# Adding x by identity products, with identity and mask made on GpSimd, in a decoder layer on eight cores

## The diff under test

- x is no longer loaded by tokens. Eight full-precision products of x_t with the identity (residual) add x into the PSUM bank of the o projection, and ScalarE copies the sum out (keep_z). x_t therefore has a buffer of its own, and its load is cut in two.
- GpSimd makes the identity and the rounded mask (memset and affine_select); only the rotary table is still loaded.
- Eight of the roundings of weights (8, 14, 17, 22, 23, 24, 28, 31) and one of x go from ScalarE to VectorE. The means of ct, three of the four scalings of the softmax (0, 1 and 3), two of the four copies of q and k (1 and 2) and the copy into z1 are on ScalarE.
- Context tiles 0, 1 and 2 are loaded later.
- The last 1/std is a square root on ScalarE and a reciprocal on VectorE; ScalarE readies the root's table ahead of it, and writes its half of the output in one instruction.
- The orders of TensorE, ScalarE and VectorE are new, the order of the feed-forward products above all.

```diff
-LAST_CHUNK = (2, 4, 10, 14, 17, 23, 26, 31,)
...
+LAST_CHUNK = (3, 7, 8, 15, 19, 23, 27, 31,)
...
-        x_in_sb, v_at, z_at = tile("x_in_sb", [S, D]), place(4 * D), place(4 * D)
-        x_t, z1 = at("x_t", [P, KT, S], z_at), at("z1", [S, D], z_at)
+        x_t, z1, v_at = tile("x_t", [P, KT, S]), tile("z1", [S, D]), place(4 * D)
...
-            sp.dma_start(x_t[:, :, :], x_feat).then_inc(x_t_in, 16)
-            load_w(*range(0, 9))
+            load_x(0)
+            load_w(*range(0, 2))
+            load_x(1)
+            load_w(*range(2, 7))
+            sp.dma_start(turn[:, :], rotary).then_inc(turn_in, 16)
+            load_w(*range(7, 28))
             load_ct(0)
-            sp.dma_start(tables[:, :, :], rotary_causal).then_inc(tables_in, 16)
-            load_w(*range(9, 24))
             load_ct(1)
-            load_w(*range(24, 26))
-            load_ct(2)
-            load_w(*range(26, 32))
+            load_w(*range(28, 32))
             load_cf(0)
             load_cf(1)
-            sp.dma_start(x_in_sb[:, :], x_tok).then_inc(x_in, 16)
-            load_w(*range(32, 34))
+            load_ct(2)
+            load_w(*range(32, 35))
             load_low()
-            load_w(*range(34, 40))
+            load_w(*range(35, 40))
...
+            def residual(n):
+                g = STAGES.index("o0") + n
+                need(qk_steps[g - 4], QK_MIXED)
+                need(ident_set)
+                need(x_t_in[n], 16)
+                for k in range(GROUP * n, GROUP * n + GROUP):
+                    last = pe.matmul(ACC[g][0:S, (k - GROUP * n) * P:(k - GROUP * n + 1) * P], x_t[:, k, :], ident[:, :],
+                                     start=f"res{n}" in OPENS and k == GROUP * n,
+                                     stop=f"res{n}" in CLOSES and k == GROUP * n + GROUP - 1)
+                last.then_inc(residual_added[n], 1)
...
                 need(z_steps[1], Z_SET)
+                need(z_steps[0], Z_ROUNDED)
+                need(cf_steps[0], CF_ROUNDED)
...
             turn_qk(2)
+            residual(0)
+            turn_prob(1)
             native(18)
-            turn_prob(0)
             turn_qk(3)
-            turn_prob(1)
             high(19)
             mask_scores(1)
+            turn_prob(0)
+            score(1)
+            high(16)
+            high(20)
             low(16)
-            score(1)
-            high(20)
+            residual(1)
+            low(17)
+            high(17)
+            low(19)
+            native(21)
             low(20)
...
+            high(24)
             head_out(1)
             low(25)
-            high(28)
             low(24)
-            high(24)
-            high(29)
+            high(25)
             low(27)
             low(26)
+            high(26)
+            high(28)
+            high(27)
+            high(29)
+            high(30)
+            turn_z(0)
+            low(30)
             low(29)
-            high(27)
+            low(28)
             high(31)
-            high(26)
-            high(30)
-            low(30)
-            low(28)
-            turn_z(0)
             low(31)
             cscore_high(0)
             turn_z(1)
             cscore_low(0)
+            turn_means()
             cscore_high(1)
             turn_z_mean()
             cscore_low(1)
             correct()
             keep_warm()
             keep_warm()
+            keep_warm()
             turn_cp()
-            keep_warm()
             mix(0, "a")
             mix(0, "b")
+            mix(0, "d")
             mix(0, "c")
-            mix(0, "d")
+            mix(1, "d")
             mix(1, "c")
+            mix(1, "a")
             mix(1, "b")
             turn_z2(0)
...
+            add_low("f0")
+            ffn("fb", "lh", 2)
             ffn("f0", "lh", 2)
-            ffn("f0", "hl", 1)
-            ffn("fb", "hl", 0)
-            ffn("f0", "lh", 0)
-            ffn("fb", "hl", 3)
-            ffn("fa", "hl", 2)
-            ffn("fb", "hl", 2)
-            ffn("fa", "hl", 3)
-            low_rank()
+            add_low("fa")
+            add_low("fb")
             ffn("fb", "lh", 1)
             ffn("fb", "lh", 0)
-            add_deviation()
-            ffn("fb", "lh", 2)
-            ffn("f0", "lh", 3)
-            ffn("f0", "hh", 2)
+            ffn("fa", "lh", 0)
             ffn("fa", "lh", 1)
-            add_low("fb")
-            ffn("f0", "hh", 3)
-            add_low("f0")
-            ffn("fa", "lh", 2)
-            ffn("f0", "lh", 1)
-            ffn("fa", "hh", 2)
-            add_low("fa")
-            ffn("fb", "lh", 3)
-            ffn("fa", "lh", 3)
...
+            def set_y():
+                act.wait_ge(ln_steps[2], BACK_SET)
+                act.activation(y[:, half(0)], FFN["f0"], ACT.Identity, bias=ln[2][:, 4:5],
+                               scale=ln[2][:, 3:4]).then_inc(y_set[0], 1)
+
+            def spread():
+                act.wait_ge(ln_steps[2], LN_AGGR)
+                act.wait_ge(eps_set, 1)
+                act.activation(ln[2][:, 2:3], ln[2][:, 1:2], ACT.Sqrt, bias=eps_y[:, 0:1]).then_inc(ln_steps[2], 1)
+
+            def ready_root():
+                act.wait_ge(ident_set, 1)
+                act.activation(root_table[:, :], ident[:, 0:1], ACT.Sqrt).then_inc(root_table_set, 1)
...
+            def ctx_mean(c):
+                act.wait_ge(ct_in[c], 16)
+                act.activation(ct[c][:, :], ct[c][:, :], ACT.Copy, accum_out=ct_sum[:, c:c + 1]).then_inc(ct_steps[c], 1)
+                act.wait_ge(ct_steps[c], CT_SUMMED)
+                act.activation(ct_back[:, c:c + 1], ct_sum[:, c:c + 1], ACT.Copy, scale=-1.0 / D).then_inc(ct_steps[c], 1)
+
+            def normalise(a):
+                act.wait_ge(prob_steps[a], INVERTED)
+                for i in range(GROUP):
+                    last = act.activation(prob[:, a, i, :], prob[:, a, i, :], ACT.Copy, scale=inv[:, a, i:i + 1])
+                last.then_inc(prob_steps[a], 1)
...
+            def keep_z(n):
+                act.wait_ge(residual_added[n], 1)
+                wait_acc(act, STAGES.index("o0") + n)
+                copy(z1[:, half(n)], ACC[STAGES.index("o0") + n][0:S, :]).then_inc(z_steps[n], 1)
...
+            keep_prob_t(3)
+            round_w(27)
             keep_v(1)
-            keep_prob_t(3)
-            round_w(28)
-            round_w(27)
+            ctx_mean(1)
             round_heads(1)
+            round_ct(1)
             round_w(29)
             round_w(30)
-            round_w(31)
+            ctx_mean(0)
+            keep_z(0)
+            round_ct(0)
+            round_cf(0)
+            round_z(0)
+            round_cf(1)
+            keep_z(1)
+            ctx_mean(2)
+            round_z(1)
+            round_ct(2)
             keep_means()
-            round_cf(0)
-            round_ct(1)
-            round_cf(1)
-            round_ct(2)
-            round_z(0)
+            keep_z_mean()
             round_w(32)
-            round_z(1)
-            keep_z_mean()
-            round_w(34)
-            round_a()
+            round_w(33)
             cross_exp()
-            set_x1(0)
             round_cp(0)
             round_cp(1)
+            round_w(35)
+            set_x1(0)
+            round_w(36)
+            set_x1(1)
             round_w(37)
-            round_w(35)
-            set_x1(1)
-            round_w(36)
             round_z2(0)
-            round_w(33)
+            round_a()
+            round_z2(1)
             round_w(39)
-            round_z2(1)
             round_w(38)
+            round_w(34)
+            round_b()
             round_b_again()
-            round_b()
-            set_y(1)
-            set_y(0)
+            ready_root()
+            spread()
+            set_y()
             act.wait_ge(y_set[0], 1)
-            act.wait_ge(y_set[1], 1)
             act.dma_start(out[:, half(0)], y[:, half(0)]).then_inc(out_done, 16)
...
             def measure(i):
                 dve.wait_ge(ln_stat[i], 2 if i < 2 else 4)
                 dve.bn_aggr(ln[i][:, 0:2], ln_stats[:, i, :, :] if i < 2 else y_stats[:, :, :]).then_inc(ln_steps[i], 1)
-                dve.wait_ge(ln_steps[i], LN_AGGR)
-                if i == 2:
-                    dve.wait_ge(eps_set, 1)
-                dve.tensor_scalar(ln[i][:, 2:3], ln[i][:, 1:2], eps_y[:, 0:1] if i == 2 else EPS, None,
-                                  ALU.add).then_inc(ln_steps[i], 1)
+                if i < 2:
+                    dve.wait_ge(ln_steps[i], LN_AGGR)
+                    dve.tensor_scalar(ln[i][:, 2:3], ln[i][:, 1:2], EPS, None, ALU.add).then_inc(ln_steps[i], 1)
+
+            def invert_spread():
...
+            def round_w(*chunks):
+                for c in chunks:
+                    wait_raw(dve, c)
+                    if c in RESIDUAL:
+                        dve.wait_ge(residual_in[c % RING], 2)
+                    if c >= RING:
+                        wait_used(dve, c - RING)
```

(196 more changed lines are left out.)

131 lines of the change are left out of this document (57 added, 74 removed).

## What the kernel has to compute

```python
x = _layernorm(x + _L0_attn_ref(x, Wq, Wk, Wv, Wo))          # 16 heads of 64, rotary, causal, softmax
x = _layernorm(x + _L0_xattn_ref(x, ctx_4096))               # softmax(x ctx^T) ctx
x = _layernorm(x + _L0_ffn_ref(x, weight, bias, lora_A, lora_B, lora_start_indices))
```

## The kernel as it stood

| | before |
|---|---|
| time, median of 3 (us) | 113.86 (113.09 to 114.32) |
| time of the profiled execution (us) | 113.46 |
| span of its slowest core (us) | 111.7 (all cores 109.2 to 111.7) |
| TensorE matmul busy (us) | 95.5 (85%), 463 instructions |
| VectorE busy (us) | 78.0 (70%), 126 instructions |
| ScalarE busy (us) | 57.1 (51%), 96 instructions |
| GpSimd busy (us) | 3.0, 10 instructions |
| DMA | 26.24 MB, mean 235 GB/s |
| loads that the change touches (KB) | x_in_sb 448, tables 112, ident 64, x_t 448, ct 512 each |
| mean granted TensorE clock | 0.965 on this core |

### One profiled run, no edit

One profiled execution on the slowest core, in us unless ns is written; L12 is line 12 of the kernel. 1 busy time (PEld: TensorE's weight loads), 2 busy tenths in 40 slices (PEclk: granted clock), 3 DMA queues, 4 the chain that ended last, 5 costly groups with the idle time before them and its releaser, 6 DMA issues.

```text
span 111.7 us, 1312 instructions; the slowest of 8 cores (109.2 to 111.7 us)
## 1 busy us (share of the span) xinstructions
PE 95.5 (85%) x463; PEld 62.7 (56%) x463; DVE 78.0 (70%) x126; ACT 57.1 (51%) x96; POOL 3.0 (3%) x10
## 2 busy tenths in 40 slices
PE   4948798999999979999919999969979999999600
PEld 2303234555666547776516677738758689886400
DVE  1012007759999596989399995579998899978640
ACT  5030033335637587479945796765088989000030
POOL 1000000000000000000000000000100000410010
PEclk9999999999999999999996799999999999999975
DMA  2979898999999999999999999999994000000014
GB/s 30 235 237 323 273 355 301 313 357 329 304 314 346 352 342 327 327 330 307 318 320 329 315 328 252 232 257 242 324 411 197 6 0 0 0 0 0 0 37 128
DMA packets 7813, 26.24 MB, mean 235 GB/s; under 512 B 1024, under 2 KB 1504, under 8 KB 7808
## 3 DMA queue, kind: packets, MB, share of 16 engines
q1 hardware_dynamic: 7536, 25.88, 74.5%
q10 hardware_dynamic: 272, 0.30, 0.9%
HBM read 25.71 MB, written 0.46 MB: 234 GB/s over the span
## 4 chain that ended last, share of the span: by engine, by line
DMA 47%; PE 15%; DVE 10%; issue 10%; ACT 6%; SPq 5%; POOL 1%; POOLq 1%; ACTq 0%
DMA w_raw<-w_all 31%; DMA ct<-ctx_tok 16%; PE bank L299 8%; DVE w_lo L805 5%; SPq L234 5%; ACT w_hi L635 3%; PE bank L311 2%; DVE ct_sum L862 2%; PE bank L322 2%; POOL ln L1093 1%; PE bank L366 1%; ACT ct_hi L659 1%; ACT y L668 1%; PE bank L348 1%; DVE z L934 1%
## 5 line engine op out<-in xcount | busy, mean ns | idle before, releaser
L805 DVE TENSOR_TENSOR w_lo<-w_raw,w_hi 128x1024 fp32r<-128x1024 f32 x30 | 35.7, 1221 | 12.1 <-ACT w_hi L635 11.9
L635 ACT ACTIVATE w_hi<-w_raw 128x1024 fp32r<-128x1024 f32 x30 | 31.2, 1057 | 23.7 <-DMA w_raw<-w_all 22.8
L322 PE MATMUL bank<-w_raw,x_t 128*112 128x512 f32 x40 | 18.7, 598 | 3.4 <-DMA w_raw<-w_all 3.4
L322 PEld LDWEIGHTS bank<-w_raw,x_t 128*112 128x112 f32 x40 | 6.7, 176 | 11.7 <-issue 8.3
L299 PE MATMUL bank<-w_hi,xz_hi 128*112 128x512 f32 x28 | 12.1, 432 | 0.7 <-ACT w_hi L635 0.7
L299 PE MATMUL bank<-w_hi,xz_lo 128*112 128x512 f32 x28 | 11.0, 394 | 0.0
L311 PE MATMUL bank<-w_lo,xz_hi 128*112 128x512 f32 x28 | 9.6, 435 | 0.2
L668 ACT ACTIVATE y<-bank,ln 112x256 f32<-112x256 f32 x2 | 1.0, 559 | 12.1 <-DVE ln L910 12.1
L299 PEld LDWEIGHTS bank<-w_hi,xz_hi 128*112 128x112 f32 x28 | 4.9, 174 | 3.7 <-ACT w_hi L635 1.8
L299 PE MATMUL bank<-w_hi,hz_hi 128*112 128x512 f32 x16 | 6.9, 432 | 0.0
L299 PE MATMUL bank<-w_hi,hz_lo 128*112 128x512 f32 x16 | 6.8, 424 | 0.0
(11 more groups left out here) (123 smaller groups left out, 152.3 us busy)
## 6 DMA issues: line engine op xcount, KB each, us to landing
w_raw<-w_all SPq DMA_DIRECT2D x40, 512.0 KB, 15.9
ct<-ctx_tok SPq DMA_DIRECT2D x3, 512.0 KB, 16.8
cf_raw<-ctx_feat SPq DMA_DIRECT2D x2, 752.0 KB, 16.9
x_t<-x_feat SPq DMA_DIRECT2D x1, 448.0 KB, 6.1
x_in_sb<-x_tok SPq DMA_DIRECT2D x1, 448.0 KB, 19.7
a_raw<-lora_a SPq DMA_DIRECT2D x1, 256.0 KB, 20.8
b_raw<-lora_b_bias SPq DMA_DIRECT2D x1, 256.0 KB, 21.0
out<-y SPq DMA_DIRECT2D x2, 112.0 KB, 2.1
```

What stands on the lines that cost most here:

```text
L322: last = pe.matmul(ACC[g][0:S, :], x_t[:, KK * ck + kk, :], w_raw[c % RING][:, kk, :], start=(name in OPENS and kk == 0), stop=(name in CL ...
L635: return act.activation(to, frm, ACT.Copy)
L805: return dve.tensor_tensor(to, a, b.bitcast(F32), ALU.subtract)
```

## Forecast, written ahead of the run

Loads were taken to pace the kernel until about 84 us, TensorE close behind. 1.4 + 0.8 - 0.8 + 0.5 = 1.9 us off 113.86 gave 112.0 us, with 109.8 to 114.2 us expected 8 times in 10.

## Timing with the edit

The kernel now needs 5.7% less time.

The kernel after takes 107.14 us (median; 106.99 to 107.8) beside 114.09 us of the kernel before in the same comparison: a ratio of 0.943, with a 95% interval of 0.935 to 0.951. That is 6 to 7 us less; 1.9 us had been counted. In some executions of most kernels here the cores of a die run at a lower granted clock and end some per cent later; the ratios leave them out, and where only one or two others were left, their times are given one by one.

What follows compares the result with a forecast made beforehand.

Steps and rivals of the forecast that it cites:

- The loads pace the kernel until about 84 us, and TensorE is close behind: Until about 84 us: DMA engines full at some 300 GB/s; TensorE idled 2.3 us and 1.7 us in two windows.
- The load of x by tokens gates cross-attention: Step into cross-attention: VectorE idle 2.0 us for the copy of x, inside TensorE's 1.7 us gap; 1.4 us saved.
- 0.57 MB less are worth 1.9 us of loads: Loads: the second x, the identity and half of the mask go, about 0.57 MB, 1.9 us at 303 GB/s.
- Earlier weights and moved roundings give back 0.8 us: TensorE's 2.3 us softmax wait: weights 9 to 27 land earlier, eight roundings change engine; 0.8 us saved.
- Eight identity products cost 1.3 us, 0.8 us of it on the path: Adding x on TensorE: 0.9 us, perhaps 1.3 us with starts, partly in idle time; 0.8 us charged.
- The end gives 0.5 us: From the add of eps to the output: root and reciprocal 0.3 us less, one output instruction 0.2 us less.
- Nothing for the new order of the feed-forward products: Last products of TensorE: their new order was counted as no gain.
- The strongest way to the other side: 72 to 84 us: a late context tile's mean in ScalarE's queue holds TensorE back 3 us; kernel ends at 115.2 us.

## Afterwards

### Why the prediction got the direction and missed the size

The kernel became 6 to 7 us faster (a ratio of 0.943, interval 0.935 to 0.951) where 1.9 us had been forecast, from 113.86 to 112.0 us with a range down to 109.8 us. The main cause: the new TensorE runs without a gap from 24 us until cross-attention, where the old one stood 4.8 us, and it reaches cross-attention (the first product of its scores) at 68.4 us instead of 74.4 us, all medians of the eight cores. In the old kernel the second load of x, by tokens, set that time: on seven of the eight cores the scores start 2.1 us after x has landed. With x added by identity products instead, and nothing else changed, the old kernel reached them 3.1 us earlier. The other 2.9 us came with the rest of the change, above all the later context loads, the roundings shared by two engines and the engines' new orders.

In the new kernel none of three parts can be taken back. With x loaded by tokens again it took 114.3 us and began the cross scores at 74.9 us; with the eight weight roundings and one of x back on ScalarE its ratio to the old kernel was 0.998 and they began at 73.7 us; with the context tiles loaded early the ratio was 0.977 and they began at 70.9 us. These losses at the start of the cross scores, 6.5, 5.3 and 2.5 us, sum to far more than the gain of 6.0 us, so they are not shares of it. That each part keeps TensorE ahead only while the other two do would explain this. So would the engines' orders, which had been fitted to all three parts and were not fitted again; no run tells these two apart.

Point by point:

- *The loads pace the kernel until about 84 us, and TensorE is close behind.* Wrong for the new kernel: the loads shrank by 0.57 MB, worth 1.9 us, while the start of cross-attention moved by 6.0 us and TensorE had no gap. From 60 to 72 us the DMA engines are full on every core in both kernels (a share of 0.98 to 1.02), yet they move 319 to 337 GB/s in the new one and 286 to 305 GB/s in the old. So the full share was no sign that the loads could come no faster; what slowed them is not shown.
- *The load of x by tokens gates cross-attention.* Right, and under-counted. 1.4 us were taken for it, less 0.8 us for the products in its place, so 0.6 us in all; the identity products alone, in the old kernel, gave a ratio of 0.971 (0.961 to 0.981) and 3.1 us at the start of the cross scores. The step that failed was to size this gate by TensorE's gap on the slowest core. There the turn of z (the transposing of the sum that needs x) waited 0.7 us, and TensorE's whole gap from 72 to 84 us was 1.7 us; on six other cores the wait was 2.2 to 3.5 us. The slowest core had stood 2.3 us for the softmax and then had half clock for 2 us, so it came late to x and waited less; but its scores still started last, at 75.4 us, because its x landed last, at 73.3 us beside 71.2 to 72.5 us. With x by identity products the same core was the slowest again, with 0.2 us of softmax wait, and the cores' spans were 106.1 to 108.0 us.
- *0.57 MB less are worth 1.9 us of loads.* The size is about right where bytes were tested: the new kernel with the 448 KB loaded and not read took 109.23 us instead of 107.14 us (ratio 0.970 beside 0.943), although the cross scores began at 68.2 us as before. These bytes delay the last context tile and the mix by 1.3 us. The sum had counted only the wait and put the bytes behind it at nothing.
- *Earlier weights and moved roundings give back 0.8 us.* This term was mis-sized too: with the new orders of the engines these parts hold the 2.9 us that the identity products leave. Early context tiles cost the new kernel 2.5 us at the start of the cross scores, and weight roundings on ScalarE alone 5.3 us. The term had been bounded by one wait (the softmax) on one core, while the runs show several: with the roundings back on ScalarE, TensorE waited 2.1 to 3.4 us for v. One rounding of 128x1024 takes 683 ns on VectorE and 1051 ns on ScalarE, so moving eight takes 8.4 us from ScalarE and puts 5.5 us on VectorE.
- *Eight identity products cost 1.3 us, 0.8 us of it on the path.* The work was under-counted. The 18.7 us had been divided by 40 rows, but two rows are one full-precision product (20 products, 0.94 us each), so a quarter of the columns is 0.23 us and eight are 1.9 us. Two stretches of 0.88 and 0.87 us show in the chain that ended last, 1.75 us. What they cost on the path was not measured by itself; with the load of x gone beside them the old kernel was 3% faster.
- *The end gives 0.5 us.* From TensorE's last product to the end of the span 6.45 us became 6.15 us: 0.3 us. The steps themselves shrank as counted (aggregate or add to output 1.07 to 0.76 us, the output from 1.02 us to 0.78 us), but the stores did not gain all of it. No run had this part by itself.
- *Nothing for the new order of the feed-forward products.* No gain came: from the first cross score to the last product 29.6 us became 29.9 us. Beside the old kernel with identity products alone, 28.9 us, it is 1.0 us more; how much of this is the new order is open.
- *The strongest way to the other side: ScalarE's fuller queue holds TensorE back 3 us at 72 to 84 us, and the kernel ends at 115.2 us* (0.2 us more than 112.0 + 3). It did not come. ScalarE rose from 6.9 to 10.1 us of 12 in that window, and TensorE from 10.3 to 11.3 us. With the roundings left on ScalarE something like it does come, earlier: TensorE's wait for v, and the kernel was as slow as the old one.

A theory made behind the result fell too. By it the softmax wait and the x wait were nearly the whole loss of the old kernel. With x by identity products and the context means moved off VectorE, which ends the softmax wait, the old kernel took 110.36 us (one execution), no better than with x alone (109.8 and 109.9 us).

What stays open: how the 2.9 us between the old kernel with identity products (71.3 us) and the new one (68.4 us) divide between the order of the loads, the shared roundings and the engines' new orders. The first two were only taken out of the new kernel, one at a time; the new orders were not run by themselves, and neither was the identity and mask made on GpSimd, which takes 0.12 MB of loads away.

### What to carry to other kernels

When TensorE waits at several places in a row, read the waits on every core: the slowest core can have come late to a gate and then shows a short wait at it. Set the time at which a load lands beside the start of the step behind it; where the distance is the same on nearly every core, the load is the gate, however short the wait. Then ask of each engine's queue and of the order of loads what stands ahead of the step that TensorE needs; a sum of single waits undercounted them here. Before dividing a group's time by its count, check how many rows one product makes.

### What the runs showed of the hardware

- VectorE rounds 128x1024 fp32 from SBUF to fp32r in 683 ns, where the subtraction of two such tiles takes 1218 ns. The Trainium skill, "VectorE: DVE Perf Modes", section "Mode 2×_2P — use both read ports for one tensor", says that an operation with one tensor from SBUF can use both read ports and double its rate for fp32, and one with two tensors can't. The trace agrees, with 1.8 times the rate for the rounding; and the fp32 copy out of PSUM into z1 on VectorE, 112x512, took 0.68 us, as long as the add that it replaced (0.69 us).
- TensorE's granted clock fell to 0.50 (1.2 GHz) after gaps of 2 us (core 1 of before, 60 to 62 us) and 6 us (the kernel after with x by tokens, 70 to 76 us), and stayed at 1.00 in all windows from 0 to 96 us of the slowest core after. It does not fall after every such gap: in the same execution of the kernel before, core 7 stood 3.5 us for z and had 0.57 to 0.58 from 74 to 78 us, and core 0 stood 2.9 us for it and kept 1.00 to 96 us.
- Eight full-precision products of 128 columns leave 16 rows of 272 ns in the trace, which overlap: 1.75 us in all.
- A share of busy DMA engines of 1.0 is not one rate: from 60 to 72 us, at shares of 0.98 to 1.02, the cores moved 286 to 305 GB/s before and 319 to 337 GB/s after.
- The root's table cost nothing that shows at the end. The Trainium skill, "ScalarE: Activation LUTs", section "What ACT_TABLE_LOAD costs", gives some 2.7 us for a change of tables. Here the load is one row of 1.28 us at 90.06 us, ahead of a first root on a column of the identity, and its neighbours on ScalarE are 0.02 us away on either side, so this trace shows 1.3 us for the change and not 2.7 us. ScalarE then sat idle 8.15 us before the last root, which took 0.29 us.
